# VectorE's order inside the attention blocks: early groups between two sums, reciprocals later, two value groups moved to the next pair

## The diff under test

Four things move. (1) In a block with two adds, VectorE now does the first add, then the groups and maxima in `EARLY` (groups that end in the first half of the block's steps, and the small "t" maxima), then the second add, and the other groups last. (2) The two reciprocals and the multiply of `divide` go from a head's blocks 1, 2, 3 to its blocks 3, 4, 4 (counted from 0). (3) In a middle pair the first head sums five blocks on VectorE instead of four and the second seven instead of eight: block 17 of the pair is left to TensorE, block 5 comes to VectorE. (4) `LATE` falls from 64 to 32: the first pair produces 144 matmul steps in its 16 gaps instead of 112, every later group of every pair comes two groups earlier, and the last pair is left with two value groups instead of four; the last pair visits every second block throughout, and the DMA lists follow.

```diff
 def visit(b):
-    w, x = b // 32, b % 32
-    return x % (2 if w == 0 or (w == NP - 1 and x >= 16) else 4) == 0
+    return b % (2 if b // 32 in (0, NP - 1) else 4) == 0
-LATE = 64
+LATE = 32
+EARLY = set()
     if _b in T_AT:
         ended((T_AT[_b], "t", 0), _other, ENDS[_b])
+        EARLY.add((T_AT[_b], "t", 0))
+    _start = _done
     while _done < target(_b):
         _done += 1
         if _done % 16 == 0:
             _n = _done // 16 - 1
             ended(STREAM[_n][:3], 6 + (HEADN + _n) % 2, ENDS[_b])
+            if 2 * (_done - _start) < target(_b) - _start:
+                EARLY.add(STREAM[_n][:3])
-SUMMED = [b % 4 < (2 if b % 32 >= 16 and 1 <= b // 32 < NP - 1 else 1) for b in range(NB)]
+IN_FOUR = (1, 2, 1, 1, 1, 2, 2, 2)
+SUMMED = [b % 4 < (IN_FOUR[b % 32 // 4] if 1 <= b // 32 < NP - 1 else 1) for b in range(NB)]
@@ sync: order of the value transposes
-                for g in VORD[w][4:]:
+                for g in VORD[w][6:]:
                     turn_values(w, g)
                 spill(w - 1, 1)
             spill(w, 0)
-            for g in VORD[w + 1][:4]:
+            for g in VORD[w + 1][:6]:
                 turn_values(w + 1, g)
-        late = VORD[w][4:]
+        late = VORD[w][6:]
         turn_values(w, late[0])
-        turn_values(w, late[1])
         spill(w - 1, 1)
-        turn_values(w, late[2])
...
-        turn_values(w, late[3])
+        turn_values(w, late[1])
@@ vector
-        def accumulate(b):
+        def accumulate(b, k):
             x = pt4[b % 5]
-            e.wait_ge(a_ex, 2 * b + 2)
-            if b % 16 == 0:
+            if b % 16 == 0 and k == 0:
+                e.wait_ge(a_ex, 2 * b + 2)
                 if b >= 16:
                     e.wait_ge(p_to, b // 16)
                 e.tensor_tensor(out=acc3, in0=x[:, :, 0, :], in1=x[:, :, 1, :], op=ALU.add).then_inc(v_ac, 1)
-                return
-            for th in range(2):
-                e.wait_ge(v_ac, SUMS[b] + th)
-                e.tensor_tensor(out=acc3, in0=acc3, in1=x[:, :, th, :], op=ALU.add).then_inc(v_ac, 1)
+            elif b % 16 > 0:
+                e.wait_ge(a_ex, 2 * b + 2)
+                e.wait_ge(v_ac, SUMS[b] + k)
+                e.tensor_tensor(out=acc3, in0=acc3, in1=x[:, :, k, :], op=ALU.add).then_inc(v_ac, 1)
             if b >= 1 and SUMMED[b - 1]:
-                accumulate(b - 1)
+                accumulate(b - 1, 0)
             if b >= 16 and b % 16 == 0:
                 copy_out(b // 16 - 1)
             for (p, kind, i) in ENDS[b]:
-                empty(p, kind, i)
-            if b >= 16 and 1 <= b % 16 <= 3:
-                divide(b // 16 - 1, b % 16 - 1)
+                if (p, kind, i) in EARLY:
+                    empty(p, kind, i)
+            if b >= 1 and SUMMED[b - 1]:
+                accumulate(b - 1, 1)
+            if b >= 16 and b % 16 == 3:
+                divide(b // 16 - 1, 0)
+            if b >= 16 and b % 16 == 4:
+                divide(b // 16 - 1, 1)
+                divide(b // 16 - 1, 2)
+            for (p, kind, i) in ENDS[b]:
+                if (p, kind, i) not in EARLY:
+                    empty(p, kind, i)
```

## What the kernel has to compute

```python
def attn(x, Wq, bq, Wk, bk, Wv, bv, Wo, bo):        # x: (2, 4096, 2048)
    q, k, v = x @ Wq + bq, x @ Wk + bk, x @ Wv + bv
    q, k, v = (t.reshape(B, S, 32, 64).transpose(0, 2, 1, 3) for t in (q, k, v))
    weights = softmax(einsum('bdsh,bdth->bdst', q, k) / sqrt(32))
    feats = einsum('bdst,bdth->bdsh', weights, v)
    return feats.transpose(0, 2, 1, 3).reshape(B, S, 2048) @ Wo + bo
def ffn(x, wq_gate, s_gate, wq_up, s_up, wq_down, s_down):   # 5632 hidden, int32 weights
    lin = lambda x, wq, s: einsum('bsd,hd->bsh', x, (wq - 128) * s[:, None])
    return lin(silu(lin(x, wq_gate, s_gate)) * lin(x, wq_up, s_up), wq_down, s_down)
x = x + attn(layernorm(x), ...)
x = x + ffn(layernorm(x), ...)
```

## Baseline

| | before |
|---|---|
| median of 3 runs | 2840.65 us (2839.68 to 2905.93) |
| profiled execution: its own time | 2840.88 us |
| profiled execution: span of the slowest core | 2839.3 us |
| TensorE matmul busy | 2723.6 us (96%) |
| VectorE busy | 1512.6 us (53%) |
| ScalarE busy | 1461.1 us (51%) |
| granted TensorE clock, mean of the cores | 0.997 to 0.998 |
| chain that ended last, by engine | PE 89%, issue 3%, ACT 3%, DVE 2%, DMA 2% |
| exponentials (L935) | 1024, 1082.5 us, 1110 ns each |
| VectorE's adds of sums (L725) | 304 groups, 420.9 us busy, 1385 ns each |

### One profiled run, no edit

One profiled execution on the slowest core, in us unless ns is written; L12 is line 12 of the kernel. 1 busy time (PEld: TensorE's weight loads), 2 busy tenths in 40 slices (PEclk: granted clock), 3 DMA queues, 4 the chain that ended last, 5 costly groups with the idle time before them and its releaser, 6 DMA issues.

```text
span 2839.3 us, 48332 instructions; the slowest of 8 cores (2831.9 to 2839.3 us)
## 1 busy us (share of the span) xinstructions
PE 2723.6 (96%) x17728; PEld 1130.4 (40%) x17826; DVE 1512.6 (53%) x1652; ACT 1461.1 (51%) x1348; POOL 360.3 (13%) x381
## 2 busy tenths in 40 slices
PE   5989999999999999999999998999999999999999
PEld 3533333333333333333333333344444444444443
DVE  7745765765766765766766764662232323222233
ACT  5977666666666666666666667524223031321301
POOL 3330211211211211211211211000000000000000
PEclk9999999999999999999999999999999999999999
DMA  9812123122123122012012114728547172654714
GB/s 271 253 20 36 31 35 50 30 35 51 30 35 51 29 34 48 18 27 40 18 27 40 18 27 115 251 37 257 155 129 227 45 226 86 201 155 127 227 46 178
DMA packets 158204, 263.77 MB, mean 93 GB/s; under 512 B 86346, under 2 KB 90264, under 8 KB 145432
## 3 DMA queue, kind: packets, MB, share of 16 engines
q1 hardware_dynamic: 148312, 224.95, 27.5%
q0 software_dynamic: 9664, 35.73, 7.7%
HBM read 261.95 MB, written 20.71 MB: 100 GB/s over the span
## 4 chain that ended last, share of the span: by engine, by line
PE 89%; issue 3%; ACT 3%; DVE 2%; DMA 2%; POOL 0%; ACTq 0%; DVEq 0%; SPq 0%; POOLq 0%
PE PSA L1039 32%; PE PSA L1275 11%; PE PSA L1224 11%; PE PSA L1231 11%; PE PSA L1090 9%; PE PSA L1115 8%; PE PSA L1177 3%; PE PSA L1122 2%; ACT pt L935 2%; DMA xst<-xb 2%; DVE kk L635 1%; ACT lnst L906 1%; PE PSA L1133 0%; PE PSA L1146 0%; DVE vts L642 0%
## 5 line engine op out<-in xcount | busy, mean ns | idle before, releaser
L935 ACT ACTIVATE pt<-PSA,biasB 128x1024 bf16<-128x1024 f32 x1024 | 1082.5, 1110 | 552.3 <-PE PSA L1090 534.2
L1039 PE MATMUL PSA<-lnxT,wb 128*128 128x512 bf16 x4352 | 1010.8, 380 | 38.5 <-DVE kk L635 24.5
L1039 PEld LDWEIGHTS PSA<-lnxT,wb 128*128 128x128 bf16 x4352 | 395.1, 98 | 614.7 <-issue 197.3
L725 DVE TENSOR_TENSOR acc<-acc,pt 128x1024 f32<-128x1024 f32 x304 | 420.9, 1385 | 160.6 <-ACT pt L935 143.0
L1090 PE MATMUL PSA<-qq,kk 64*128 64x512 bf16 x2048 | 318.6, 382 | 16.4 <-ACT pt L935 15.4
L1224 PE MATMUL PSA<-ln2xT,wgb 128*128 128x512 bf16 x1379 | 310.7, 380 | 5.3 <-ACT wgb L944 2.4
L1231 PE MATMUL PSA<-ln2xT,wub 128*128 128x512 bf16 x1381 | 309.5, 379 | 1.4
L993 ACT ACTIVATE gsil<-PSA,sgc 128x1024 bf16<-128x1024 f32 x44 | 49.0, 1113 | 488.2 <-PE PSA L1224 488.2
L842 DVE SCALAR_TENSOR_TENSOR gub<-PSA,suc,gsil 128x1024 bf16<-128x1024 f32 x44 | 56.5, 1284 | 445.8 <-PE PSA L1231 445.8
L533 POOL TENSOR_TENSOR sq<-kk 128x512 bf16<-128x512 bf16 x128 | 218.6, 1727 | 537.5 <-DVE kk L635 470.6
L1115 PE MATMUL PSA<-pt,vv 128*32 128x512 bf16 x4096 | 281.9, 383 | 0.3 <-issue 0.2
(11 more groups left out here) (111 smaller groups left out, 1646.0 us busy)
## 6 DMA issues: line engine op xcount, KB each, us to landing
wdi<-wd SPq DMA_DIRECT2D x44, 1024.0 KB, 6.2
xst<-xb SPq DMA_DIRECT2D x32, 1024.0 KB, 13.1
wb<-wq POOLq DMA_DIRECT2D x16, 512.0 KB, 7.1
wob<-wo POOLq DMA_DIRECT2D x16, 512.0 KB, 7.2
owbf<-wob SPq DMA_DIRECT2D x4, 2048.0 KB, 23.6
out<-res SPq DMA_DIRECT2D x8, 1024.0 KB, 4.1
wb<-wk POOLq DMA_DIRECT2D x15, 512.0 KB, 7.4
wb<-wv POOLq DMA_DIRECT2D x15, 512.0 KB, 6.1
```

The lines of the kernel that those rows point to most:

```text
L725: e.tensor_tensor(out=acc3, in0=acc3, in1=x[:, :, th, :], op=ALU.add).then_inc(v_ac, 1)
L935: e.activation(out=pt[b % 5][:, qh * TO:(qh + 1) * TO], in_=bkf(2 * qh, 2), func=AF.Exp, bias=biasB[w % 2][:, x // 16:x // 16 + 1], scale= ...
L1039: m = e.matmul(ps.rearrange("p (i t) -> p i t", t=128), wt[:, fi * 128:(fi + 1) * 128], lnx4[:, i, :, fi, :], start=(fi == 0), stop=(fi == ...
```

## Timing with the edit

Change in run time: -1.6%.

| | before | after |
|---|---|---|
| median of three executions | 2839.68 us | 2795.56 us |
| ratio after / before, 95% interval | | 0.9844 [0.9822, 0.9867] |
| span of the slowest core, profiled execution | 2839.3 us | 2793.5 us |
| TensorE matmul busy | 2723.6 us (96%) | 2725.3 us (98%) |
| VectorE busy | 1512.6 us | 1507.4 us |

The changed kernel is 1.6% faster: 44.1 us. Of each kernel one further execution ran with a lower granted clock on half of the chip (2905.93 and 3218.64 us); such executions are left out of all times and ratios from here on.

What follows compares the result with a forecast made beforehand. TensorE was taken as the limit, with 46.3 us of waits for VectorE to win; less 6 us staying, 40 us, and the exchange at nought, 2840.65 - 40 = 2800.7 us. Predicted 2801 us, between 2786 and 2826 us.

Steps and rivals of the forecast that it cites:

- That only waits can be won: Middle pairs: every engine's work stays the same in number, so only TensorE's 46.3 us of waits for VectorE can be won.
- The key group's wait: Middle pairs: with block 17's adds taken away and the reciprocals moved behind, 1.75 us a pair goes whole, 24.5 us together.
- The value group's wait: Middle pairs, ahead of the small "t" matmul: one add fewer, 1.28 us, exceeds the 0.8 us lost; all 11.4 us goes.
- The rest at the "t" maxima: Middle pairs: maxima come one add earlier; 0.4 of 0.74 us a pair stays, about 6 us of 10.4 us.
- The 32 matmuls from the last pair to the first: First and last pair: TensorE has some room in the first; the exchange counts as nought, give or take 4 us.
- The way to a slower kernel: Query groups in blocks 5 and 7: waits of 3.6 us in 14 pairs lose 50 us, about 2851 us; no separate chance.

## Afterwards

### Why the prediction was right

**The cause.** TensorE produces the next pair's queries, keys and values in groups of 16 matmuls, which alternate between two PSUM banks. In each of the 14 middle pairs of heads it stood still at three places, because VectorE, working down its fixed list, made two adds of 1.23 us (and in one place a reciprocal of 1.75 us) before it emptied a full bank that TensorE wanted next: that of a key group, that of a value group, and that of the small "t" maxima. The kernel before lost 46.3 us so; the changed one loses 3.8 us. A middle pair went from 106.34 to 103.09 us, 14 of them give 45.5 us, and the median fell by 44.1 us. The strongest part is the split of the two adds, which lets an urgent bank be emptied between them: added alone to the kernel before, it brought 2803.3 us, that is 36.4 of the 44.1 us. The parts overlap: with the split alone taken out, the other parts still brought 26 us (2813.6 us). No engine was relieved: VectorE has 1652 operations in both kernels, ScalarE 1348.

**That only waits can be won.** Right. The prediction took the three lines of TensorE's waits on VectorE as the bound of the gain, and the gain is 44.1 us against 46.3 us of waits. The time in which TensorE is busy stayed: 102.85 us in a middle pair, after 103.05 us.

**The key group's wait, 24.5 us.** It went whole, as was said. The prediction credited two things: the adds of block 17 that go to TensorE, and the reciprocals that move back. These are enough: with the split taken out and both of these left in, no wait for a key group was seen. But they were not needed in full. With both undone and the split kept only 8.0 us of key wait came back; with one of them undone, none; and the split alone cut this wait from 24.5 to 6.1 us, since it lets the key group go after the first add. The prediction looked for the split in the two late waits alone and missed that two remedies met at this one. Each moves the group earlier, and what exceeds the room is worth nothing.

**The value group's wait, 11.4 us.** Right in cause and size: it was to go because one add less stands ahead of it. That add takes 1.22 us, and 0.8 us a pair were lost. With both adds put first again the wait came back at 11.4 us.

**The rest at the "t" maxima.** Right in kind, a little too large: 6 us were estimated to stay, 3.8 us did. Two adds of neighbouring blocks (2.54 us) still stand ahead of these maxima.

**The 32 matmuls from the last pair to the first.** The sum was right, the reason was not. The prediction set their exchange at nought because it saw room for TensorE in the first pair, where ScalarE is busy for 27.97 of 32 us. At the pace of 2.70 us for 12 of these matmuls, 32 of them are 7.2 us. The first pair grew by 5.4 us, and TensorE's idle time in it did not shrink: 7.44 us before (75.34 - 67.90), 7.63 us after (80.75 - 73.12). Its waits there for exponentials even grew, from 5.8 to 7.5 us:

```profile
PE PSA L1090 <- ACT pt L935: 5.8, 15, 0.6
```

```profile
PE PSA L1102 <- ACT pt L947: 7.5, 15, 0.6
```

So the idle time took up none of them. Why the pair grew by less than 7.2 us was not traced. That the exchange came out near nought was luck: the last pair happened to give back 4.7 us. With this shift alone undone the kernel took 2792.9 us, no slower than the full change.

**The way to a slower kernel.** The prediction's strongest rival was that TensorE would wait 3.6 us a pair for the query groups, which take 3.10 us to empty and now fall beside the new adds of block 5. It did not come. VectorE does go from query group to adds to query group without a rest of more than 0.04 us. But no line of TensorE's waits in the middle pairs names them. The first query group was emptied by 575.91 us, as this stretch of VectorE's timeline shows; TensorE wanted its bank after four of the 12 matmuls that start at 576.41 us, at about 577.3 us. The alternating banks left 1.4 us to spare.

```profile
569.22 2.55 DVE L728 TENSOR_TENSOR acc<-acc,pt 128x1024 f32<-128x1024 f32 x2
572.82 3.09 DVE L632 TENSOR_SCALAR qq<-PSA,bqs 64x512 bf16<-64x512 f32 x4 [1.05 <-PE PSA L1051]
575.95 2.55 DVE L728 TENSOR_TENSOR acc<-acc,pt 128x1024 f32<-128x1024 f32 x2
578.53 3.10 DVE L632 TENSOR_SCALAR qq<-PSA,bqs 64x512 bf16<-64x512 f32 x4
```

```profile
576.41 2.76 PE L1051 MATMUL PSA<-lnxT,wb 128*128 128x512 bf16 x12
```

**What the sum left over.** The prediction gave 40 us, the measurement 44.1 us. 2.2 us of the difference are the "t" maxima. About 3 us more come from the waits themselves: a middle pair shrank by 3.25 us, its waits by (46.3 - 3.8) / 14 = 3.04 us. Most of the other 0.2 us lies in the matmuls around a wait. Twelve of them without a break are shown as 2.76 us; with a wait after the eighth they are shown as 1.90 and 1.02 us, 0.16 us more. With the reciprocals and the adds of block 17 put back, the 14 middle pairs took 10.3 us more than in the full change (1453.3 against 1442.9 us), for 8.0 us of waits that came back. The other way, the first and the last pair together took 0.7 us more.

### What to carry to other kernels

When the bounding engine waits on a helper that is itself half idle, the order of the helper's list is the lever: take the total and the count of each wait line, and look which operations stand directly ahead of the late one. Splitting a long pair of operations so that the urgent short one goes between them was worth 36 us here when added alone, and 18 us beside the other remedies, with no work saved. Remedies for the same wait do not add up: compare each with the slack that the others leave. And idle time of TensorE in a stretch that leans on another engine is no proof of room for more work: in the first pair 7.4 us of it took up none of 32 added matmuls.

### What the runs showed of the hardware that was not expected

VectorE's adds of two SBUF operands are not always 1.23 us. Where GpSimd squares queries or keys at the same time they take up to 2.05 us, and GpSimd's squares lengthen too. In the changed kernel, VectorE:

```profile
581.95 3.98 DVE L728 TENSOR_TENSOR acc<-acc,pt 128x1024 f32<-128x1024 f32 x2 [0.32 <-ACT pt L947]
```

and GpSimd, first beside VectorE's copies from PSUM, then beside these adds:

```profile
608.25 2.04 POOL L536 TENSOR_TENSOR sq<-kk 128x512 bf16<-128x512 bf16 x2 [22.88 <-PE PSA L1025]
```

```profile
581.84 3.02 POOL L536 TENSOR_TENSOR sq<-qq 128x512 bf16<-128x512 bf16 x2 [1.25 <-DVE qq L632]
```

Two adds take 3.98 us here and 2.55 us at 569.22 us; two squares take 3.02 us beside the adds and 2.04 us at 608.25 us. The Trainium skill has a ground for it in "GPSIMD Engine Reference", section "1. Specifications": GpSimd's interfaces to SBUF are shared with VectorE, with contention when VectorE's instruction has two SBUF inputs; the trace agrees, with 0.7 us more for an add. Over the whole kernel the mean of GpSimd's squares of keys fell from 1727 to 1367 ns by the change, and that of its squares of queries rose from 1073 to 1288 ns. That this is because fewer of the first and more of the second now meet adds fits the rows above, but no run isolates it. TensorE waited for neither.
